# Head 0's probability tiles turned by VectorE and DMA instead of TensorE, with the slots around them shifted

**Profiler page.** How to read it: one execution, slowest core, us unless ns; L and a number is a source line. 1 busy time by engine, 2 the same in 40 slices (tenths; PEclk the granted TensorE clock), 3 DMA queues, 4 the chain that set the end, 5 groups by cost and what they waited for, 6 DMA issues and landing times.

```text
span 874.9 us, 15381 instructions
## 1 busy us (share of the span) xinstructions
PE 843.7 (96%) x4632; PEld 638.4 (73%) x4632; DVE 662.8 (76%) x1678; ACT 671.3 (77%) x1440; POOL 570.4 (65%) x450
## 2 busy tenths in 40 slices
PE   4999999999999999999999999999999999999975
PEld 2876777687777768777786877778687776868743
DVE  4565969698696968969696896969689696978644
ACT  5877787878878797887878788787878878797643
POOL 3786759576785866677586667758666775867110
PEclk9999999999999999999999999999999999999978
DMA  4231542635326262533526255362625426140000
GB/s 150 35 96 39 97 110 47 167 62 131 86 65 136 52 165 63 119 95 73 136 50 161 64 117 96 65 145 52 160 63 101 113 57 151 44 109 13 13 1 24
DMA packets 74098, 77.09 MB, mean 88 GB/s; under 512 B 6305, under 2 KB 56609, under 8 KB 74017
## 3 DMA queue, kind: packets, MB, share of 16 engines
q1 hardware_dynamic: 73584, 75.52, 37.2%
q10 hardware_dynamic: 432, 0.59, 0.2%
HBM read 41.55 MB, written 5.18 MB: 53 GB/s over the span
## 4 chain that ended last, share of the span: by engine, by line
PE 86%; DVE 2%; ACT 0%; issue 0%; POOL 0%; ACTq 0%; POOLq 0%; DVEq 0%
PE score L465 49%; PE flip L490 9%; PE headsT L508 6%; PE side L564 6%; PE score L476 6%; PE flip L556 3%; PE side L559 2%; PE side L548 1%; PE flip L548 1%; PE score L564 1%; PE headsT L516 1%; PE flip L554 1%; PE side L543 1%; PE side L556 0%; DVE d_max L782 0%
## 5 line engine op out<-in xcount | busy, mean ns | idle before, releaser
L465 PE MATMUL score<-adj_r,w_hi 128*128 128x512 f32 x1024 | 309.0, 423 | 2.6 <-DVE w_lo L799 2.5
L970 POOL TENSOR_TENSOR w_lo<-w,w_hi 128x1024 fp32r<-128x1024 f32 x126 | 301.5, 2393 | 10.3
L465 PE MATMUL score<-adj_r,w_lo 128*128 128x512 f32 x1024 | 276.6, 392 | 0.0
L747 DVE TENSOR_SCALAR zero_pen<-score 128x512 bf16<-128x512 f32 x256 | 172.3, 673 | 127.2 <-PE score L465 124.7
L648 ACT ACTIVATE prob<-neg_h,neg_max 128x512 f32<-128x512 f32 x256 | 183.7, 718 | 62.0 <-DVE neg_max L757 60.7
L465 PEld LDWEIGHTS score<-adj_r,w_hi 128*128 128x128 f32 x1024 | 181.3, 189 | 62.3 <-issue 29.9
L465 PEld LDWEIGHTS score<-adj_r,w_lo 128*128 128x128 f32 x1024 | 192.2, 188 | 43.3
L963 POOL CAST w_hi<-w 128x1024 fp32r<-128x1024 f32 x126 | 131.0, 1039 | 136.0 <-PE score L465 93.4
L757 DVE CUSTOM_DVE_ANT_0 neg_h<-score,zero_pen 128x512 f32<-128x512 f32 x256 | 177.0, 692 | 33.7 <-issue 0.5
L682 ACT ACTIVATE w<-f_all,f,row_scale 128x512 f32<-128x512 f32 x252 | 198.9, 809 | 0.0
L664 ACT COPY probT<-flip 128x512 f32<-128x512 f32 x192 | 110.0, 573 | 45.4 <-PE flip L490 45.4
(11 more groups left out here) (106 smaller groups left out, 863.4 us busy)
## 6 DMA issues: line engine op xcount, KB each, us to landing
pairT<-turned SPq DMA_DIRECT2D x224, 128.0 KB, 2.3
adj_sb<-in_adj SPq DMA_DIRECT2D x15, 1024.0 KB, 7.2
f_all<-f_rows_dram SPq DMA_DIRECT2D x60, 256.0 KB, 8.1
xT_sb<-in_xT SPq DMA_DIRECT2D x16, 256.0 KB, 8.3
x_sb<-in_x SPq DMA_DIRECT2D x16, 256.0 KB, 2.9
out<-out_sb SPq DMA_DIRECT2D x16, 256.0 KB, 2.6
f_rows_dram<-f_rows SPq DMA_DIRECT2D x15, 64.0 KB, 6.1
adj_sb<-in_adj ACTq DMA_DIRECT2D x2, 256.0 KB, 7.1
```

Source lines behind the costliest of these rows:

```text
L465: mm = nc.tensor.matmul(score[s % RING][:], part[:, b, i * P:(i + 1) * P], adj_r[t.p][:, b, :], start=(part is w_hi[k] and b == 0), stop=( ...
L747: nc.vector.tensor_scalar(zero_pen[s % 2][:], score[s % RING][:], 0.0, -BIG, ALU.is_equal, ALU.mult).then_inc(s_pen, 1)
L970: nc.gpsimd.tensor_tensor(w_lo[h % 2][:, part, :], w[h % 2][:, part, :], w_hi[h % 2][:, part, :].bitcast(F32), ALU.subtract).then_inc(s_lo, 1)
```

**Old kernel.**

| | before |
|---|---|
| median of three runs | 877.32 us (876.3 to 878.3) |
| profiled execution, its own time | 876.66 us |
| its span | 874.9 us |
| granted TensorE clock, mean | 0.988 of full speed |
| PE busy | 843.7 us (96%) |
| DVE busy | 662.8 us (76%) |
| ACT busy | 671.3 us (77%) |
| POOL busy | 570.4 us (65%) |
| chain that ended last, PE | 86% of the span, of that L490 (flips) 9% |
| L490 PE flips | 832 matmuls, 125.2 us busy |
| L767 DVE block flips | 112, 79.0 us busy |

**Computes.**

```python
# graph attention
row_zero = jnp.all(adj_mat == 0, axis=-1, keepdims=True)
adj = jnp.where(row_zero, jnp.float32(1e-06), adj_mat)
support = (inputs @ weight).reshape(b, n, H, D).transpose(0, 2, 1, 3)
f1 = jnp.einsum('bhnd,hd->bhn', support, weight_u[..., 0])[:, :, None, :]
f2 = jnp.einsum('bhnd,hd->bhn', support, weight_v[..., 0])[:, :, :, None]
logits = f1 + f2
w = jnp.where(logits >= 0, logits, NEG_SLOPE * logits)
masked = jnp.einsum('bhik,bkj->bhij', w, adj)
mask = masked != 0
attn = jax.nn.softmax(jnp.where(mask, masked, -jnp.inf), axis=3)
attn = jnp.where(mask, attn, 0.0)
out = jnp.einsum('bhij,bhjd->bhid', attn, support)
out = out.transpose(0, 2, 1, 3).reshape(b, n, H * D)
gnn = jnp.tanh(out + bias + inputs @ proj_w.T + proj_b)
x = layernorm(x + gnn)
# dense attention
v, q, k = (relu(x @ W.T + b) for W, b in ((Wv, bv), (Wq, bq), (Wk, bk)))
scores = jnp.einsum('bih,bjh->bij', q, k)
h = jnp.clip(scores * mask, 0.0, CLAMP_HI) - NEG_PENALTY * (1.0 - mask)
x = layernorm(x + jnp.einsum('bij,bjh->bih', softmax(h, axis=2), v))
```

**Modification.** Head 0 joins the heads whose tiles VectorE turns in blocks (`MOVED`), in graphs 1 to 14. Its blocks go into the buffer of head 3's turned tiles, and 16 DMAs of their own move them to `probT[0]`. The block flip of an earlier tile is now issued between a tile's penalty and its mask. The row maximum of dense tiles is negated by the reduction itself, and one reciprocal serves all four dense tiles. The remaining flips on TensorE come four slots behind instead of three, and the values and the jobs behind them one slot later; the tables of slots follow.

```diff
...
 P = 128
 NB = N // P
 SLOTS = 20
-LAG_T = 3
+LAG_T = 4
 LAG_C = LAG_T - 1
 LAG_B = 2
-MOVED = (1, 2)
+MOVED = (0, 1, 2)
 PAIR = (1, 2)
 FIRST_MOVED = NB + MOVED[0] * NB
 Q = 32
...
 HALVES = 2
 UNITS = {4: 0, 8: 1, 12: 2, 16: 3}
-VALUES = 4
-HEADS = 6
+VALUES = 5
+HEADS = 7
 NEXT_HEAD = 3
 SECOND = 1
-SECOND_LATER, LAST_LATER = 2, -1
+SECOND_LATER, LAST_LATER = 1, -2
 LOGITS = {3: ((1, 0), (1, 1), (1, 2), (1, 3)), 4: ((2, 0),), 5: ((2, 1),), 6: ((2, 2),), 7: ((2, 3),),
...
 ROWSUMS = {4: 0, 5: 1, 6: 2, 10: 3}
 ROW_SCALE = 12
 HEAD_SCALE = 2
-TANH = 7
-RESIDUAL = 7
-CENTRE = 10
-STATS2 = {5: ("o0", (0,)), 6: ("o1", (1,)), 7: ("o3", (2, 3))}
-END_STATS2 = {10: ("o3", (0, 1, 2, 3))}
+TANH = 8
+RESIDUAL = 8
+CENTRE = 11
+STATS2 = {6: ("o0", (0,)), 7: ("o1", (1,)), 8: ("o3", (2, 3))}
+END_STATS2 = {12: ("o3", (0, 1, 2, 3))}
+LAST_STATS2 = {5: ("o0", (0,)), 6: ("o1", (1,)), 7: ("o3", (2, 3))}
 WRITE_OUT = 16
 SLOPE = 0.2
...
-NEXT_JOBS = {3: "f2", 8: "sp0", 10: "sp1", 12: "f1"}
-DENSE_JOBS = {4: "o0", 5: "o1", 6: "o2", 7: "o3"}
+NEXT_JOBS = {3: "f2", 9: "sp0", 11: "sp1", 12: "f1"}
+DENSE_JOBS = {5: "o0", 6: "o1", 7: "o2", 8: "o3"}
+LAST_DENSE_JOBS = {4: "o0", 5: "o1", 6: "o2", 7: "o3"}
 END_DENSE_JOBS = {4: "o0", 5: "o1", 7: "o2", 8: "o3"}
-PREV_JOBS = {14: "x1t", 16: "q", 17: "k", 18: "v"}
+PREV_JOBS = {15: "x1t", 16: "q", 17: "k", 18: "v"}
 SECOND_PREV_JOBS = {15: "x1t", 17: "q", 18: "k", 19: "v"}
-SECOND_FLIPS = {4: (-3, -2), 5: (-1,)}
-SECOND_COPIES = {4: (-2, -1)}
+SECOND_FLIPS = {4: (-4, -3), 5: (-2, -1)}
+SECOND_COPIES = {4: (-3, -2, -1)}
 FIRST_JOBS = {0: "f2", 1: "f1"}
 SCALAR_JOBS = ("f2", "x1t", "q", "k", "sp0", "sp1", "first_sp0", "first_sp1")
 AHEAD_JOBS = ("x1t", "q", "k")
 SECOND_JOBS = {4: "first_sp0", 6: "first_sp1", 7: "f2", 9: "sp0", 11: "sp1", 12: "f1"}
-PLACES = {"sp1": "flip0", "x1t": "flip1", "q": "flip0", "k": "flip1"}
+PLACES = {"sp0": "flip0", "sp1": "flip1", "x1t": "flip0", "q": "flip1", "k": "flip0"}
 END_PLACES = {"k": "headsT", "v": "flip0", "o0": "score0", "o1": "score1", "o2": "score2", "o3": "score3"}
 BANKS = ("side", "flip0", "flip1", "headsT", "score0", "score1", "score2", "score3")
...
         if self.next:
             jobs.update(FIRST_JOBS if g < 0 else SECOND_JOBS if g == 0 else NEXT_JOBS)
         if self.dense:
-            jobs.update(END_DENSE_JOBS if g == GRAPHS else DENSE_JOBS)
+            jobs.update(END_DENSE_JOBS if g == GRAPHS else LAST_DENSE_JOBS if g > GRAPHS else DENSE_JOBS)
         if self.prev:
             jobs.update(SECOND_PREV_JOBS if g == SECOND else PREV_JOBS)
         self.job = dict(sorted(jobs.items()))
...
         if self.g == SECOND and s < NB + lag:
             return (SECOND_FLIPS if lag == LAG_T else SECOND_COPIES).get(s, ())
-        return [s - lag] if self.has_tile(s - lag) and not self.is_moved(s - lag) else []
+        if self.g == GRAPHS and s == 0:
+            return [-lag, 1 - lag]
+        at = s - lag + (self.g >= GRAPHS)
+        return [at] if self.has_tile(at) and not self.is_moved(at) else []
     def is_moved(self, s):
...
         turned = sb("turned", [P, QS, NB, len(PAIR), P])
         probT = {h: sb(f"probT{h}", [P, NB, N]) for h in range(H + 1) if h not in PAIR}
         pairT = sb("pairT", [P, QS, NB, len(PAIR), P])
+        turned_0 = probT[H - 1][:].rearrange("p c (j x) -> p c j x", j=NB)
         scrap = sb("scrap", [P, N], BF16)
...
                 sp.dma_start(f2_all[:, h, :].rearrange("p (b c) -> p b c", b=NB),
                              f_dram[q:q + 1, :, h, :].broadcast_to([P, NB, P])).then_inc(s_f2_all[h], 16)
+            def move_head_0(t):
+
+                sp.wait_ge(s_blocks, t.block_no(FIRST_MOVED + NB))
+                sp.wait_ge(s_value, t.g)
+                sp.nop(nofuse=True)
+                for k, a in itertools.product(range(QS), range(QS)):
+                    c = (a + k) % QS
+                    sp.dma_start(probT[0][c * Q:(c + 1) * Q, a, :].rearrange("r (j x) -> r j x", j=NB),
+                                 turned_0[a * Q:(a + 1) * Q, c, :, :]).then_inc(s_moved_0, 16)
+
             def move_pair(t):
                 sp.wait_ge(s_blocks, t.block_no(FIRST_MOVED + NB * len(MOVED)))
...
                     sp.wait_ge(s_side, (t.side["first_sp1"] if g == 0 else t.before.side["sp1"]) + 1)
                     sp.nop(nofuse=True)
                     load_xT(g + 2)
+                if t.moved:
+                    move_head_0(t)
                 if t.next:
                     load_f2(t, 3)
                 if t.moved:
...
                 o = 1 - t.p
                 pe.wait_ge(s_probT, t.flip_no(-1) + 1)
                 if t.before.moved:
+                    pe.wait_ge(s_moved_0, moves(t.moved_turns))
                     pe.wait_ge(s_moved_pair, moves(t.moved_turns))
                 if due(t.g - 1):
                     pe.wait_ge(s_x1, t.g - 1)
...
                     for h in range(H):
                         if h in PAIR:
                             probs = pairT[:, :, b, h - PAIR[0], :].rearrange("p a (i q) -> p i a q", i=NB)
+                        elif h in t.before.moved:
+                            probs = probT[h][:, :, b * P:(b + 1) * P].rearrange("p a (i q) -> p i a q", i=NB)
                         else:
                             probs = probT[h][:, :, b * P:(b + 1) * P]
                         mm = nc.tensor.matmul(headsT[h * D:(h + 1) * D, :], support[o][:, b, h * D:(h + 1) * D], probs,
...
                 if place[:5] == "score":
                     pe.wait_ge(s_masked, t.tile(DENSE + int(name[1])) + 1)
                 elif place[:4] == "flip":
-                    pe.wait_ge(s_probT, t.flip_no(DENSE + NB - 1) + 1 if not t.heads else t.flip_no(FIRST_MOVED - (2 if place == "flip0" else 1)) + 1)
+                    pe.wait_ge(s_probT, t.flip_base + NB * t.dense - (1 if place == "flip0" and t.heads else 0))
                 if name == "f2":
                     for b in range(NB):
                         mm = nc.tensor.matmul(into[b * D:(b + 1) * D, 0:P], w_f[:], xT_now[:, b * P:(b + 1) * P],
...
                         act.wait_ge(s_side, t.before.side["o3"] + 1)
                     if t.group(s) < H and s >= 0 and due(t.g):
                         act.wait_ge(s_value, t.g)
+                    if t.group(s) == H - 1 and t.moved:
+                        act.wait_ge(s_moved_0, moves(t.moved_turns + 1))
                 h, i = t.group(s), s % NB
                 if h in PAIR:
                     op = nc.scalar.copy(pairT[:, :, :, h - PAIR[0], i * Q:(i + 1) * Q].rearrange("p a j q -> p j a q"),
...
                 h, i = UNITS[s - s % NB], s % NB
                 dve.wait_ge(s_exp, t.tile(s) + 1)
-                into = turned[:, :, :, h - PAIR[0], :]
+                if h == 0 and i == 0:
+                    dve.wait_ge(s_value, t.g)
+                into = turned_0 if h == 0 else turned[:, :, :, h - PAIR[0], :]
                 if h == PAIR[0] and i == 0 and due(t.moved_turns):
                     dve.wait_ge(s_moved_pair, moves(t.moved_turns))
                 nc.vector.transpose(out=into[:, :, :, i * Q:(i + 1) * Q],
...
             def mask_dense(t, s):
                 n, i = t.tile(s), s - DENSE
-                step = 2 * (NB * (t.g - 2) + i)
+                step = NB * (t.g - 2) + i
                 dve.wait_ge(s_score, n + 1)
                 dve.wait_ge(s_exp, n - RING + 1)
                 if i == 0:
...
                 nc.vector.scalar_tensor_tensor(out=neg_h[s % RING][:], in0=score[s % RING][:], scalar=CLAMP_HI,
                                                in1=cap[t.p][:, i, :], op0=ALU.min, op1=ALU.min).then_inc(s_dmax, 1)
                 dve.wait_ge(s_dmax, step + 1)
-                nc.vector.tensor_reduce(d_max[:, i:i + 1], neg_h[s % RING][:], AX_X, ALU.max).then_inc(s_dmax, 1)
-                dve.wait_ge(s_dmax, step + 2)
-                nc.vector.tensor_scalar(d_neg_max[:, i:i + 1], d_max[:, i:i + 1], -1.0, None,
-                                        ALU.mult).then_inc(s_masked, 1)
+                nc.vector.tensor_reduce(d_neg_max[:, i:i + 1], neg_h[s % RING][:], AX_X, ALU.max, negate=True)\
+                    .then_inc(s_masked, 1)
             def round_part(unit, h, lo, hi):
...
                 dve.wait_ge(s_side, t.side[name] + 1)
                 if i == 0 and due(t.g - 2):
                     dve.wait_ge(s_out, t.g - 2)
-                nc.vector.reciprocal(d_recip[:, i:i + 1], d_sums[:, i:i + 1]).then_inc(s_dinv, 1)
-                dve.wait_ge(s_dinv, NB * (t.g - 2) + i + 1)
+                if i == 0:
+                    dve.wait_ge(s_exp, t.tile(DENSE + NB - 1) + 1)
+                    nc.vector.reciprocal(d_recip[:], d_sums[:]).then_inc(s_dinv, 1)
+                    dve.wait_ge(s_dinv, t.g - 1)
                 nc.vector.scalar_tensor_tensor(out=y2[:, i, :], in0=bank(t, name)[:, 0:P], scalar=d_recip[:, i:i + 1],
                                                in1=x1[:, i, :], op0=ALU.mult, op1=ALU.add)\
```

(7 more changed lines are left out.)

**Outcome.** New time over old: 1.0134, so slower.

The changed kernel took 888.54 us (median of four runs, 887.85 to 890.38) against 876.81 us for the kernel before beside it: ratio 1.0134, 95% interval 1.0121 to 1.0146. It is slower by 11.7 us.

What follows compares the result with a forecast made beforehand. The prediction took TensorE to bound the kernel, busy for 96% of the span. 877.3 us less 24.6 us of flips plus 4 us for waits gave 857 us, range 851 to 866.

Steps and rivals of the forecast that it cites:

- The saving: Head 0's four flips leave TensorE in graphs 1 to 14: 1.76 us per turn, 24.6 us in all.
- the term for waits: Waits of the head values for the pair's move, graphs 1 to 14: 0.3 us per turn, 4 us in all.
- VectorE's load: Four added block flips per turn, 2.8 us at most, fit into VectorE's turn, which idles 4.96 us during head values.
- the landing of the pair's move: Before the head values: blocks issued until 419.0 land at 421.3 us, values begin about 422; both shift about 2 us.
- the forecast counted 0.13: Gap between penalty and mask on VectorE, 0.13 us, filled by a flip; for twelve tiles about 1.5 us.
- it trails TensorE in slots 12 to 18: VectorE falls further behind TensorE in these slots of each turn, bounded by four score buffers; no time given.
- The way to the other side that the prediction named: All 2.8 us delay the pair's move, values wait, 2.3 us per turn, kernel 885 us; slower had chance 0.04.
- a margin near zero: Between the pair's landing and the head values that read it: both shift about 2 us, so the margin stays near zero.

**Why the prediction was wrong.**

The prediction was 857 us, from 877.3 us less 24.6 us of flips that leave TensorE, plus 4 us for waits. The changed kernel took 888.54 us against 876.81 us.

**The main cause.** The change moved two ScalarE copies behind other ScalarE work, and TensorE waits for each of them turn after turn, 14 and 13 times in the kernel. With the flips four slots behind, the copy of dense tile 0 comes after the four logits of slot 3 (2.92 us) instead of ahead of them, and the dense output o0, and the head values behind it, wait. With x1's transposes in slot 15 and q still in slot 16, the copy of the transposed x1 stands behind an exponential that itself waits for VectorE, and behind a logit; it began 2.03 us after the transposes ended, and one score tile of 1.85 us does not cover that. With the copy of dense tile 0 put ahead of the logits and nothing else, the changed kernel took 869.26 us; with x1's transposes put back in slot 14 and nothing else, 875.65 us; with both, 856.28 us, beside 877.48 us for the kernel before.

**The saving was sized nearly right.** Four flips of 0.44 us per turn are 1.76 us. With both orders mended a turn took 49.93 us against 51.40 us before, 1.47 us less, and the kernel 21.2 us less, where 24.6 were counted. The trace shows the rest: the dense output o3 no longer has a flip ahead of it, starts with a gap of 0.07 us and takes 1.13 us, where others take 0.89, together 0.31 us (that the missing flip is the reason is read from the order alone). A turn of the changed kernel thus adds up: 51.40 - 1.76 + 0.31 + 1.37 (o0) + 1.06 (q) = 52.38 us, and 52.36 was measured, which leaves nothing for the rest of the change, head 0's own DMAs among it. That the kernel with both orders mended took 856.28 us, next to the 857 that was forecast for the change as it stood, is partly chance: the 0.3 us per turn set aside for the pair's move was not needed, and o3 cost about as much.

**The failed step is the term for waits,** 0.3 us per turn, 4 us in all. The two waits behind ScalarE's copies alone took 1.37 + 1.06 = 2.43 us per turn. The step looked at two places, VectorE's load and the landing of the pair's move, and never followed the two jobs whose sources came later, o0 and q, back through the ScalarE copies that they read; ScalarE appeared only as an engine that loses four copies per turn. The tables of slots in the diff say that the copies come one slot later; ScalarE's timeline before says what stands in that slot. Both were there to be read.

**VectorE's load was judged rightly, and came out lighter.** A tile with a flip takes 1.81 us where it took 2.03 before, now that the flip stands between penalty and mask: 0.22 us less, where the forecast counted 0.13. VectorE's busy time rose by 4.0 us over the kernel, for 56 more flips of 0.70 us (39 us). What the forecast also had right about VectorE is that it trails TensorE in slots 12 to 18, and that part did bite: the exponential ahead of x1's copy waited 2.50 us for a mask. Whether the wait for q would have gone with a faster VectorE alone is open. With head 0's flips cut to a quarter, which freed 1.6 us of VectorE per turn, the kernel took 890.47 us, but another VectorE instruction ahead of that mask stretched by 0.68 us, from 1.21 to 1.89, and the mask came no earlier beside TensorE's work; that copying earlier is enough is shown.

**The way to the other side that the prediction named, the pair's move landing too late, did not happen,** though its price of 885 us came near. In the changed kernel the move landed at about 481.2 us and was first read at 484.2; with both orders mended it landed by about 467.3 us and was read at 468.8. The values came near it, but never waited. The forecast had seen a margin near zero because it put the start of the values at about 422 us; its row in the kernel before says 422.9, some 1.5 us after the landing.

**A wait also costs behind itself.** The eight matmuls of o0 took 1.16 us after the wait and 0.89 without one, q's two 1.10 against 0.86. So the gaps in the trace (1.09 us listed for o0, 0.83 for q) understate what mending them brought.

The Trainium skill, "PSUM — Partial Sum Buffer", section "Engine vs sequencer instructions", calls ScalarE's queue strictly first in, first out. The traces agree: the flipped tile lay ready while ScalarE spent 2.92 us on four logits, and the copy came first once the program's order was edited. GpSimd, which reads the logits, had waited for them (0.34 us, up to 481.29), but TensorE did not wait for GpSimd there, and had no new wait when the copy went ahead of them.

**What to carry to other kernels.**

When a job moves by a slot, list what it reads and find the instruction of every other engine that makes it; then look, in that engine's timeline, at what stands ahead of that instruction in its new place. An engine that is busy for 73% of the span can still hold back TensorE, busy for 93%, if a short copy is put behind a long group of work that TensorE does not need yet. A loss of the same size in every turn points to something within the turn, here an order. The list of waits names the job that waits; where it gives only "issue" as releaser, look in the timeline of the engine that makes the job's input. Then undo one order at a time, and see whether the gains add up.

**What the runs showed of the hardware.**

A VectorE instruction of four elements per partition took 1.21 us in the changed kernel, 0.96 us before and 1.89 us with head 0's flips cut to a quarter, and 0.16 us at its shortest (0.164 us in the first turn). In the changed kernel, from the timeline of VectorE:

```profile
457.75 1.21 DVE L946 TENSOR_SCALAR row_zero<-rowsum 128x4 f32<-128x4 f32 x1
```

and from that of GpSimd:

```profile
456.53 2.41 POOL L996 TENSOR_TENSOR w_lo<-w,w_hi 128x1024 fp32r<-128x1024 f32 x1
```

In these three kernels it ended within 0.02 us of the end of a GpSimd instruction that had begun before it: at 458.96 against 456.53 + 2.41 = 458.94 us in the changed kernel, 451.77 against 451.75 before, 460.22 against 460.20 with head 0's flips cut to a quarter. The same holds in every turn from 140 us on, in all six kernels (78 rows): it ended 0.02 to 0.04 us after GpSimd's instruction, at lengths from 0.90 to 1.94 us. Where GpSimd's instruction had ended before it began, as at 43.85 us in the changed kernel, it took 0.16 us. So time that VectorE wins ahead of such an instruction can be lost in it without any gap in the timeline; the profile counts it as busy.

The Trainium skill, "SBUF — State Buffer", section "SBUF: two separate sides", says that VectorE and GpSimd share a pair of ports as an exclusive lock, which whoever starts first keeps for the whole instruction, where VectorE's instruction runs in a two-port mode or has two SBUF inputs. These ends agree with it; no view shows in which mode this instruction ran, and no run here took GpSimd's instruction away to prove it.
